# Main product with signs read in two lanes over a pair of chunks, in place of four lanes over one

**Trace summary.** The page is one execution under the profiler, slowest core; times in us unless marked ns, Lnnn a source line. Parts: engine busy times, 40 slices in busy tenths (PEclk is TensorE's granted clock), DMA queues, the critical chain, the costliest instruction groups (busy, mean ns, idle before and its releaser), DMA issues.

```text
span 1150.2 us, 19549 instructions
## 1 busy us (share of the span) xinstructions
PE 1144.9 (100%) x6995; PEld 953.0 (83%) x6995; DVE 581.6 (51%) x1433; ACT 212.2 (18%) x430; POOL 187.2 (16%) x164
## 2 busy tenths in 40 slices
PE   8999999999999999999999999999999999999999
PEld 6888888888888888888888888888888888888887
DVE  5545555445565445555454654455554546544541
ACT  5921011111111110111111111111111111111110
POOL 4311011111011110111110111101111101111010
PEclk8999999999999999999999999999999999999999
DMA  9921221111211211211112112112111121121100
GB/s 332 386 101 53 66 72 52 65 57 55 75 57 57 72 53 62 75 54 60 57 55 75 57 57 75 54 57 75 57 57 57 55 75 61 53 75 56 57 37 37
DMA packets 50966, 87.54 MB, mean 76 GB/s; under 512 B 5476, under 2 KB 9732, under 8 KB 50951
## 3 DMA queue, kind: packets, MB, share of 16 engines
q1 hardware_dynamic: 50208, 87.21, 22.1%
q10 hardware_dynamic: 742, 0.11, 0.1%
HBM read 53.72 MB, written 33.58 MB: 76 GB/s over the span
## 4 chain that ended last, share of the span: by engine, by line
PE 98%; DMA 1%; ACT 1%; POOL 0%; issue 0%; ACTq 0%; DVE 0%; POOLq 0%
PE main L610 81%; PE ring L483 8%; PE small L495 3%; PE ring L520 2%; PE spare L483 1%; PE ring L529 1%; PE small L502 1%; DMA bias_part_table<-results 1%; PE ring L640 0%; PE main L540 0%; ACT signs L343 0%; PE small L506 0%; ACT bias_rows L357 0%; ACT L395 0%; PE ring L552 0%
## 5 line engine op out<-in xcount | busy, mean ns | idle before, releaser
L610 PE MATMUL main<-signs,halves 128*128 128x512 f32 x4096 | 945.0, 388 | 0.0
L610 PEld LDWEIGHTS main<-signs,halves 128*128 128x128 f32 x4096 | 763.0, 188 | 153.4 <-issue 0.7
L308 POOL TENSOR_TENSOR xs<-xs,bias_rows 128x512 f32<-128x512 f32 x128 | 174.3, 1394 | 900.3 <-PE spare L483 892.5
L725 DVE TENSOR_TENSOR results<-main,out_scale 128x512 f32<-128x512 f32 x128 | 88.3, 689 | 287.5 <-PE main L610 224.4
L676 DVE TENSOR_TENSOR y<-ring,bias_y 128x512 f32<-128x512 f32 (+1 forms) x128 | 76.8, 622 | 218.6 <-PE ring L483 215.8
L729 DVE TENSOR_TENSOR results<-results,xs 128x512 f32<-128x512 f32 x128 | 105.8, 826 | 13.7 <-POOL xs L308 0.5
L349 ACT ACTIVATE halves<-y 128x512 fp32r<-128x512 f32 x128 | 79.8, 633 | 164.2 <-DVE y L688 164.2
L483 PEld LDWEIGHTS ring<-mixed,xs 128*128 128x128 f32 x896 | 105.0, 192 | 3.7 <-DVE mixed L660 1.4
L362 ACT ACTIVATE gate_parts<-small 128x128 f32<-128x128 f32 x32 | 8.8, 276 | 537.5 <-PE small L495 537.5
L483 PE MATMUL ring<-mixed,xs 128*128 128x128 f32 x896 | 105.7, 275 | 1.2 <-DVE mixed L660 1.2
L683 DVE TENSOR_TENSOR halves<-y,halves 128x512 fp32r<-128x512 f32 x128 | 88.0, 688 | 9.1 <-ACT halves L349 3.0
(11 more groups left out here) (87 smaller groups left out, 200.0 us busy)
## 6 DMA issues: line engine op xcount, KB each, us to landing
xs<-in_x SPq DMA_DIRECT2D x128, 256.0 KB, 3.1
out<-results SPq DMA_DIRECT2D x128, 256.0 KB, 2.5
w_loaded<-in_ffn_wT SPq DMA_DIRECT2D x16, 1024.0 KB, 8.4
bias_y<-bias_table SPq DMA_DIRECT2D x30, 64.0 KB, 3.5
out_scale<-in_scales SPq DMA_DIRECT2D x1, 512.0 KB, 4.8
mix_w<-in_mixT SPq DMA_DIRECT2D x1, 512.0 KB, 5.6
mlp_in<-in_mlp SPq DMA_DIRECT2D x1, 217.0 KB, 2.5
gate<-in_gate_w SPq DMA_DIRECT2D x1, 64.0 KB, 2.4
```

The costliest lines, as they stand in the source:

```text
L308: nc.gpsimd.tensor_tensor(xs[odd][:, columns(n)], xs[odd][:, columns(n)], bias_rows[:, columns(n)], ALU.add).then_inc(x_biased, 1)
L610: done = nc.tensor.matmul(main[n % 2][:, :].rearrange("p (l a s) -> p l a s", l=LANES, s=RUN), halves[odd][:, k, half, :], signs[:, n, k, ...
L725: nc.vector.tensor_tensor(results[n % 2][:, :], main[n % 2][:, :], out_scale[:, columns(n)], ALU.mult).then_inc(scaled, 1)
```

**Starting point.**

| what | value |
|---|---|
| time, median of 3 runs | 1152.91 us |
| the profiled execution's own time | 1151.97 us |
| its span | 1150.2 us |
| PE busy | 1144.9 us, 100% of the span |
| PEld busy | 953.0 us, 83% |
| DVE / ACT / POOL busy | 581.6 / 212.2 / 187.2 us (51 / 18 / 16%) |
| main products (line 610) | 4096, 81% of the chain that ended last |
| last main product ends, last fillers end | about 1144.8 us, 1149.9 us |
| last addition on DVE (line 729) ends | 1146.2 us |
| store of a result, from issue to landing | 2.5 us |
| PE's gaps before the first turn of the gates and before the first in-scale products | 0.61 us and 0.83 us |
| last pieces of the weight signed (ACT), last block of columns begins on PE | 61.1 us, about 59.7 us |

**Reference program.**

```python
h = gelu(gelu(cond @ W0 + b0) @ W1 + b1)
att = softmax(h @ W2 + b2)
y = einsum('boi,bih->boh', einsum('bk,koi->boi', att, weight), x) + (att @ bias_k)[:, :, None]
routing = softmax(y @ gate_w.T)                       # 8 experts
out = (y * (routing @ in_channel_scale)) @ sign(ffn_weight).T
result = x + out * (routing @ out_channel_scale) + ffn_bias
```

**Patch.**

`LANES` is 2. The host lays two chunks of the weight side by side in one row of 1024 columns (`SC = 2` was there already, as the number of chunks that one sign instruction takes), interleaved in groups of eight columns: two lanes of four columns of the even chunk, then two lanes of the odd chunk. A main product reads 64 runs of four columns with a step of 16 columns, then the second lane's 64 runs. The weight's transfers move rows of 1024 columns instead of 512, with the same bytes in all. Two `keep_warm` calls are added, 12 products before the first `gate_turn` and 13 after the first `route_transpose`. The trailing fillers become 12, in the new reading order, with stationary operands of different steps.

```diff
-LANES = 4
+LANES = 2
 RUN = 4
...
-    NB = ffn_wT.shape[1] // NW
+    NB = H // NW
...
-        w_pieces = ffn_wT.rearrange("(g c p) (n w) -> n g p c w", p=P, c=GC, w=NW)
+        w_pieces = ffn_wT.rearrange("(g c p) (n w) -> n g p c w", p=P, c=GC // SC, w=SC * NW)
...
-                sp.dma_start(w_loaded[:, n, group(g), :], w_pieces[n, g]).then_inc(w_in[u], DMA)
+                sp.dma_start(w_loaded[:, n, group(g), :].rearrange("p c w -> p (c w)")
+                             .rearrange("p (c w) -> p c w", w=SC * NW), w_pieces[n, g]).then_inc(w_in[u], DMA)
...
+            def sign_columns(n, k):
+                both = signs[:, n, k // SC * SC:k // SC * SC + SC, :].rearrange("p c w -> p (c w)")
+                return both.rearrange("p (a c l s) -> p c l a s", c=SC, l=LANES, s=RUN)[:, k % SC, :, :, :]
+
...
             gate_chunks(0)
+            keep_warm(12)
             gate_turn(0)
...
             route_transpose(0)
+            keep_warm(13)
             pe.wait_ge(stacked, 1)
             pe.wait_ge(bias_rows_kept, NB)
             in_scale(0, 0, first=True)
...
                     done = nc.tensor.matmul(main[n % 2][:, :].rearrange("p (l a s) -> p l a s", l=LANES, s=RUN),
                                             halves[odd][:, k, half, :],
-                                            signs[:, n, k, :].rearrange("p (a l s) -> p l a s", l=LANES, s=RUN),
+                                            sign_columns(n, k),
                                             start=(m % MM == 0), stop=(m % MM == MM - 1))
...
-            flat = signs[:, 0, 0, :]
-            for lanes, times in ((16, 10), (32, 9)):
-                line = flat.rearrange("p (a l s) -> p l a s", l=lanes, s=RUN)
-                to = ring[0][:, :].rearrange("p (l a s) -> p l a s", l=lanes, s=RUN)
-                for _ in range(times):
-                    nc.tensor.matmul(to, halves[1][:, 0, 0, :], line, start=True, stop=True)
+            order = sign_columns(0, 0)
+            to = ring[0][:, :].rearrange("p (l a s) -> p l a s", l=LANES, s=RUN)
+            wide = halves[1][:, :, :, :].rearrange("p k j t -> p (k j t)")
+            for begin, stride in ((0, 2), (0, 16), (8, 16)):
+                for _ in range(4):
+                    nc.tensor.matmul(to, wide[:, begin:begin + stride * P:stride], order, start=True, stop=True)
...
-    ffn_wT = a["L0_ffn_weight"].T.reshape(H, -1, LANES, NW // LANES // RUN, RUN).transpose(0, 1, 3, 2, 4)
+    ffn_wT = a["L0_ffn_weight"].T.reshape(-1, 2, P_, H // NW, LANES, NW // LANES // RUN, RUN)
+    ffn_wT = ffn_wT.transpose(0, 2, 3, 5, 1, 4, 6)
...
-        "ffn_wT": ffn_wT.reshape(H, -1),
+        "ffn_wT": ffn_wT.reshape(H // 2, -1),
```

**Estimate beforehand.** PE was taken to bound the kernel: 1152.9 - 18.4 (lanes) - 2.7 (start) - 1.0 (end) = 1130.8 us. Leaning to the lanes over the rival's 1149, it said 1134 us, range 1120 to 1153.

**Effect.** Run time went up by 1.1%.

The changed kernel takes 1165.49 us (median of 4 runs, 1165.17 to 1165.72) against 1152.95 us for the kernel before (4 runs): a ratio of 1.0108, 95% interval 1.0092 to 1.0124. It is 12.5 us slower. The profiled execution took 1165.59 us, with a span of 1163.8 us.

What follows compares the result with a forecast made beforehand.

Steps and rivals of the forecast that it cites:

- Where PE bounds the kernel, and that one product's time counts 4096 times: Main loop: products hold 81% of the chain of waits, 228.6 ns each without gaps; the other engines and DMA have slack.
- Two lanes fewer save 4.5 ns a product: Main products: if the lane turn costs, two lanes instead of four save 4.5 ns, 4096 times: 18.4 us.
- a price for each lane: Trailing fillers with 16 and 32 lanes: 44 ns over four-lane products for 19.6 more lanes, 2.24 ns a lane.
- The rival that the forecast did name: Fillers' four and eight times wider step may explain all 44 ns; main products stay, about 1149 us; no separate chance.
- The added fillers hold the clock, and 2.7 us stay: Kernel start: 12 and 13 fillers close gaps and hold the clock; 3.0 us back, less about 0.3 for outlasting fillers.
- some 5 us between the last signs and their use: Last block of columns: weights and signs run some 5 us ahead of PE, so PE keeps the gain at the start.
- One microsecond saved at the end: Kernel end: 12 fillers replace 19, the last store then sets the end, about 1 us sooner.
- The strongest case of slower: Main products spanning 1024 columns pay 2 ns more each: 8.2 us against 3.7 saved, 1157 us; chance of slower 0.15.

Runs made afterwards that it cites:

- the two tails: The kernel before with long tails of unread products replacing its 19 trailing ones, by reading order, then by place; four lanes took 224.3 and 227.3 ns.

**Why the prediction was wrong.**

**The main cause.** The kernel got slower because its products read the signs at two places in turn, of which one lies badly against the stationary operands. Each product reads two lanes of runs of four columns, 16 columns apart; an even chunk's runs begin at the first column of the 16, an odd chunk's 8 columns later. Kept to the even chunk's place for all products (it then leaves out the odd chunks' signs), with all else of the change in it, the kernel took 1138.3 us where the kernel before took 1154.1 beside it; with both places it took 1165.5, where the kernel before took 1152.95 beside it. Groups of 84 products that nobody reads, put at the end of the kernel, show the parts: 224.5 ns a product for the even place, 229.9 for the odd, 231.2 for both in turn, 228.9 for the old order of four lanes. The mean of even and odd, 227.2, is still below the old order; it is the 4.0 ns for the turns that takes the change above it. The orders of one place also read the same columns in four products running and the others in two; that this has no part in the 4.0 ns was not tested by itself. When the stationary operands were moved by 8 columns as well, the two places changed roles (224.6 became 229.0, and 229.6 became 225.2). How the loads of the stationary operands and the read get in each other's way, and why the turn costs, was not seen: with 32 stationary columns in place of 128 the old order fell only to 224.0 ns, and the plain order rose.

**Where PE bounds the kernel, and that one product's time counts 4096 times.** Right in the loop: PE has no gap there in either trace. The 0.48 us more of a batch in the ledger below are 3.8 ns for each of its 128 products, and 4096 times that is 15.4 us. The ledger of a batch in the loop, from the chains of the changed kernel and of the one with the fillers alone:

| main products of a batch | four lanes | the change | more |
|---|---|---|---|
| 82 after the in-scale products | 18.78 us | 18.94 us | 0.16 us |
| 36 after the gates' turn | 8.04 | 8.21 | 0.17 |
| 10 after the routing's transposition | 2.29 | 2.44 | 0.15 |

The sum is 0.48 us; 31 times, 14.9, and the two spans are 14.8 us apart. Only the first row is the difference between the steady rhythms that the two orders have in most of the kernel, 226.7 and 228.8 ns from start to start. In the other two the old order runs in a faster rhythm of 223.3 ns, and the new one does not; behind the transposition seven of its products even take 239 to 248 ns.

**"Two lanes fewer save 4.5 ns a product."** This is the step that failed: in place of 4.5 ns less, a product takes 3.8 ns more. The forecast took a price for each lane from the old trailing fillers and gave it to every product. The size was met, by half of the chunks read alone: the even place is 4.4 ns faster than the four lanes. But the sum gave it to all 4096 products. In the diff the odd chunk's two lanes begin 8 columns into the step, where the old order covered all four places of the step within each product. The price per lane, drawn from trailing fillers whose runs also lay 64 and 128 columns apart, is no rule: one lane alone took 231 to 248 ns in such groups, and two lanes 8 columns apart in one chunk took the whole kernel to 1176.2 us. The rival that the forecast did name, that the distance between the runs and not the lanes explains those fillers, was the better reading of them: with runs 32 columns apart, eight lanes took 248.9 ns a product and four lanes 251.7, and the whole kernel with the latter 1255.4 us. But that rival left the main products as they were, 1149 us, and they did not stay.

**The added fillers hold the clock, and 2.7 us stay.** The first half was right: the granted clock is 1.00 throughout, and 24 fillers and 13 main products lost 1.2 us each. The second half failed. With the fillers alone PE reached the last block of columns 2.5 us early and waited there for signs, 0.49 and 0.80 us, and the next batch began 0.6 us early. The forecast had put some 5 us between the last signs and their use, because it took the last block to begin on PE at about 59.7 us. It begins at 55.5 us, so that the first product that needs the last piece of signs starts at 61.8, and they are ready at 61.1. The slack was 0.75 us, and beyond it PE's time is bounded by the weights' transfers. In the changed kernel even this was not won: a chain of small transfers ahead of the first main products took longer (9.61 us in place of 7.86), those products began 0.4 us later than before, and the third batch begins at 97.8 us in both kernels.

**One microsecond saved at the end, by 12 trailing fillers in place of 19.** Right: from the start of the last main product to the end of the span it was 5.8 us and is 4.9.

**The range and the way to slower.** The range ended at 1153. The strongest case of slower was 1157 us, with 2 ns more a product for a reach over 1024 columns. Its direction came true, but not for its reason: the even place alone has the same reach and took 1138.3 us. And a product of the change costs 3.8 ns more in the mean, not 2.

The Trainium skill bears on this. Its page "SBUF — State Buffer", section "Who interferes with whom", gives PE two independent read ports, one for the moving and one for the stationary operand. Read by itself, that leaves no reason why moving the stationary operand by 8 columns should matter; here it changed a product from 224.6 to 229.0 ns, and the measurement decides. The Trainium skill's page "Advanced Engine Details and Errata", section "SBUF Cachelines", says that accesses in one line of 16 bytes run at full speed. Each run of four float32 columns is such a line in all these orders, and yet a start 8 columns later moved a product from 224.5 to 229.9 ns, and four lanes with runs 32 columns apart instead of 16 took 20.86 us for 82 products instead of 18.78; the rule does not tell these orders apart.

**What to carry to other kernels.**

When an interleaved layout serves two operands in turn, check what differs between the two: where their runs begin in the step, and where that lies against the other operand of the same engine. A gain measured for one of them is not the gain of both. To compare access orders, put some 80 unread products of each at the end of the kernel and read their pieces off the chain. This gave the sign and the rough size of each change, where a line through two orders that differed in two ways gave the wrong sign. It is no exact forecast: 4096 times the difference to the old order, added to the 1151.2 us of the kernel with the fillers alone, puts the change's order, two lanes in one chunk and four over a pair at 1160.5, 1169.7 and 1244.3 us, and the kernels took 1165.5, 1176.2 and 1255.4. And it needs more than one group of each order, since one order can run at two speeds. Before time won early is counted, find on the engine itself when it first needs the data, not on the engine that consumes its results.

**What the runs showed of the hardware.**

- Back-to-back products of 512 float32 columns with 128 stationary columns took 224.5 to 251.7 ns by reading order alone (groups of 84). The fastest, at 224.5, had two lanes with their runs of four columns 16 apart; plain order took 229.3, two lanes with runs 8 apart 233.5, and 32 apart cost 20 ns and more against four lanes with 16 apart. A distance of 16 is no guarantee: with only the third of the four groups of four in each 16 read, a product took 248.3.
- Moving the stationary operands by 8 columns turned the faster of two places into the slower, and the other way round.
- The same order can run in two rhythms: four lanes at 223.3 and 226.7 ns, and the second and fourth group of each 16 at 223.2 and 236.6, from start to start. In the kernel the choice follows the small products ahead, but in the two tails the four lanes took different rhythms behind the same small product. What makes the choice is open.
- With rows of 1024 columns the DMA moved 403 GB/s from 18 to 34 us, where rows of 512 had moved 386; the two other kernels of each kind show the same (403 and 404, 386 and 386). A chain of small transfers ahead of the first main products took 9.61 us in place of 7.86, in the other kernels with wide rows 9.1 and 9.6, in those with narrow rows 7.9. The main products of the change began at 26.6 us, while with the fillers alone they began at 24.9. By what way the wide rows delay the small transfers was not tried.
